# Half of the low-piece subtractions of an attention layer moved from VectorE to GpSimd

### What does this kernel compute?

```python
h = jnp.maximum(_layernorm(x, axis=-1), 0.0)
qkv = (h @ W_qkv).reshape(B, N, HEADS, 3, DIM_HEAD)
q, k, v = (jnp.transpose(qkv[..., i, :], (0, 2, 1, 3)) for i in range(3))
dots = jnp.einsum('bhid,bhjd->bhij', q, k) * scale
dots = jnp.where(m2, dots, -big)
attn = jax.nn.softmax(dots, axis=-1) * LA
attn = attn + LG * adj + LD * jnp.exp(-dist)
out = jnp.einsum('bhij,bhjd->bhid', attn, v)
x = x + jnp.transpose(out, (0, 2, 1, 3)).reshape(B, N, HEADS * DIM_HEAD) @ W_out + b_out
```

### What does the change do?

The low pieces of the even pair tiles stay on VectorE (stream L); those of the odd ones go to GpSimd (a new stream W). Each engine counts its own on a semaphore of its own, and those that wait for a low piece pick the semaphore by the tile's number. The orders of ScalarE, VectorE, GpSimd and TensorE are new; one set of them is shown (the other two are changed in the same way), the queue's order is as it was.

```diff
-    "L": ("A", tiles("low", PAIR_TILES)),
+    "L": ("A", [("low", k) for k in range(0, PAIR_TILES, 2)]),
+    "W": ("A", [("low_odd", k) for k in range(1, PAIR_TILES, 2)]),
...
-        "pool": ("KKKKGFFBBBBBFBFOOFOO"),
-        "act": ("VVEVEQHVEJQEHJJQJEEHEEHEFFZFGFEHZFQEEQHEQFEFFFHZBZEBBEFHFEBEBBHBEFBEFHBBBBEFEFHEEHFE"
-                "FFFFEHEEHFEFFBFEBHFBFEEFFHBBBBFOFFOOFFO"),
-        "dve": ("VMMIVMMVQIMVLQMMMILQIMMKKFKILBFFKMLMIMBMFBLBBIBBBBQMMQLFQFFFFFFMFILNMMIMBBFFLBMBBMIF"
-                "IBLFFMBMBBBLFFFFMFIFLNMBBBIBBBMLMBBIMBMLIFLMFMFFNIBFFBLFFLFFFFFFFFFNFBBFBBBBBBFF"),
-        "pe": ("VVSVSQVSJQJSJQKSJKKBFFZSKFPFBZFSPBQBQSPQPFFFFSZZSFBBFPSBBBFBBFSPFPFSPBBBBPSPFFFFSPFF"
-               "FSFBPFBFFPFBFFBFFPBBPPBFFBBBFF"),
+        "pool": ("KWKKKGFWFBWWBBWBBFWBWWFOOFOO"),
+        "act": ("VVVEEQHEEVQJHQJJEEHEEJFEFGEFHHFFEQEZHQFEEQHFFFBZZZFBBEEHFEEBBBBHBFBEEBHEFBFFBEHEEFHF"
+                "FFFEEHEEHFFBFFBEFEBHFFEFEBHBBBFOFOFOFFO"),
+        "dve": ("VMMVIMMIVQMMLVIQMMQMKIBMKFIKLFBFBMBMBKBFBLIMBMQBFIMQMFQFFFFFFNLIMMFIBMBMFBMBBBIMLIMF"
+                "BBBMBFFFFFIFFFMNMBLBBBBIBMMIBBBMLMFFMMFIFIBNFBFFLFFFFFFFFFFNBFBBFBBBBBFF"),
+        "pe": ("VVSVSQSVQJSQJBSJKKJKSFFBPFFBKBFQPSZQQSFPPFSFFZZZFBBSFPSBBBBBSFPPSFFFPBBBPSBFPFFFSPFF"
+               "FSFBPFBFPFFBBFFFFBBPPBPFBBFBFF"),
...
-        low_done = sem("low_done")
+        low_done = [sem(f"low_done{i}") for i in range(2)]
...
                     if part == 1:
-                        sp.wait_ge(low_done, b.nth(PAIR_TILES, k + 1))
+                        sp.wait_ge(low_done[n % 2], n // 2 + 1)
...
+            def low(b, k):
+
+                n = b.nth(PAIR_TILES, k)
+                pool.wait_ge(high_done, b.nth(PAIR_TILES, k + 1))
+                pool.tensor_tensor(pieces[:, n % PIECE_SLOTS, 1], rows[:, n % ROW_SLOTS],
+                                   pieces[:, n % PIECE_SLOTS, 0], ALU.subtract).then_inc(low_done[1], 1)
+
...
                 if e == 0 and b.nth(PAIR_TILES, k) >= ROW_SLOTS:
-                    dve.wait_ge(low_done, b.nth(PAIR_TILES, k) - ROW_SLOTS + 1)
+                    freed_by = b.nth(PAIR_TILES, k) - ROW_SLOTS
+                    dve.wait_ge(low_done[freed_by % 2], freed_by // 2 + 1)
...
                 dve.tensor_tensor(pieces[:, n % PIECE_SLOTS, 1], rows[:, n % ROW_SLOTS],
-                                  pieces[:, n % PIECE_SLOTS, 0], ALU.subtract).then_inc(low_done, 1)
+                                  pieces[:, n % PIECE_SLOTS, 0], ALU.subtract).then_inc(low_done[0], 1)
```

More of the change, by code:

```diff
@@ L557, in pair_exp @@
                 pool.tensor_tensor(th[:, t, :], th[:, t, :], adjb[:, t, :], ALU.mult).then_inc(pair_done, 1)
-            walk("pool", {("F", "ln0"): ln_scales("ln0", 0), ("F", "mask"): mask, ("F", "h0"): h0, ("B", "gexp"): gexp, ("A", "orow"): olow,
+            walk("pool", {("F", "ln0"): ln_scales("ln0", 0), ("F", "mask"): mask, ("F", "h0"): h0, ("B", "gexp"): gexp, ("A", "orow"): olow, ("A", "low_odd"): low,
                              ("F", "ln1"): ln_scales("ln1", 0), ("F", "ln2"): ln_scales("ln2", 0),
```

### Where does the old version spend its time?

The page is one execution under the profiler, slowest core; times in us unless marked ns, Lnnn a source line. Parts: engine busy times, 40 slices in busy tenths (PEclk is TensorE's granted clock), DMA queues, the critical chain, the costliest instruction groups (busy, mean ns, idle before and its releaser), DMA issues.

```text
span 2068.0 us, 46614 instructions
## 1 busy us (share of the span) xinstructions
PE 1876.4 (91%) x16542; PEld 1277.9 (62%) x16542; DVE 1628.1 (79%) x3852; ACT 1553.4 (75%) x3049; POOL 596.1 (29%) x605
## 2 busy tenths in 40 slices
PE   3378899999999999999999999999999999999766
PEld 2144567676666667666666667676666667666554
DVE  2548697989879797988979797988979797987822
ACT  1448687887978787887878787887878788796822
POOL 0102232324233233323324233323323233422221
PEclk9688999999999999999999999999999999999877
DMA  4016655656564555656564555665464555655520
GB/s 121 1 41 111 123 96 94 130 88 140 91 137 83 121 103 87 139 93 134 93 134 86 120 95 92 140 97 133 88 135 85 111 111 88 140 94 108 102 66 11
DMA packets 671988, 210.07 MB, mean 102 GB/s; under 512 B 634640, under 2 KB 654736, under 8 KB 671760
## 3 DMA queue, kind: packets, MB, share of 16 engines
q1 hardware_dynamic: 671760, 207.09, 52.5%
HBM read 47.62 MB, written 8.39 MB: 27 GB/s over the span
## 4 chain that ended last, share of the span: by engine, by line
PE 51%; DVE 25%; issue 11%; ACT 8%; POOL 3%; SPq 1%; DMA 1%; DVEq 0%; ACTq 0%; POOLq 0%
PE bank L1125 15%; PE bank L1181 6%; PE bank L1325 5%; DVE pieces L969 5%; DVE rows L955 5%; PE psS L1245 4%; PE psO L1263 4%; PE bank L1159 3%; PE bank L1199 3%; DVE stats L861 3%; PE bank L1209 2%; DVE nbias L962 2%; ACT rbuf L640 2%; PE bank L1174 2%; DVE deg L1007 1%
## 5 line engine op out<-in xcount | busy, mean ns | idle before, releaser
L702 ACT ACTIVATE rows<-rows,nbias,escale 128x512 f32<-128x512 f32 x512 | 412.9, 807 | 43.0 <-DVE nbias L962 43.0
L955 DVE CUSTOM_DVE_ANT_0 rows<-psS,mbias 128x512 f32<-128x512 f32 x512 | 341.3, 684 | 24.5 <-PE psS L1245 22.1
L969 DVE TENSOR_TENSOR pieces<-rows,pieces 128x1024 f16<-128x1024 f32 x256 | 340.1, 1328 | 11.2 <-ACT pieces L715 9.5
L715 ACT ACTIVATE pieces<-rows 128x1024 f16<-128x1024 f32 x256 | 270.0, 1055 | 3.8
L1263 PEld LDWEIGHTS psO<-vs,pt 128*128 128x128 f16 x6144 | 205.6, 98 | 65.9 <-issue 46.9
L1263 PE MATMUL psO<-vs,pt 128*128 128x64 f16 x6144 | 221.8, 194 | 5.9 <-DVE orow L982 5.3
L1245 PE MATMUL psS<-qk 64*128 64x512 f16 x1536 | 211.6, 381 | 3.9 <-DVE smax L955 2.8
L557 POOL TENSOR_TENSOR th<-th,adjb 128x512 f32<-128x512 f32 x64 | 98.7, 1573 | 325.0 <-ACT th L766 325.0
L1125 PE MATMUL bank<-cols,wqks 128*128 128x512 f16 x768 | 188.4, 386 | 3.0 <-DVE cols L941 3.0
L508 POOL TENSOR_TENSOR vpe<-moments,eps_tile 128x4 f32<-128x4 f32 x80 | 43.3, 541 | 507.8 <-DVE moments L870 507.8
L540 POOL TENSOR_TENSOR th<-th,adjb 128x512 f32<-128x512 f32 x64 | 94.9, 1493 | 178.2 <-ACT th L732 177.6
(11 more groups left out here) (182 smaller groups left out, 4140.6 us busy)
## 6 DMA issues: line engine op xcount, KB each, us to landing
rbuf<-in_adj_dram SPq DMA_DIRECT2D x16, 1024.0 KB, 6.3
adjb<-in_adj_dram SPq DMA_DIRECT2D x64, 256.0 KB, 3.7
xs<-in_x_dram SPq DMA_DIRECT2D x16, 512.0 KB, 4.4
pt<-pieces SPq DMA_TRANSPOSE x512, 3.2
out_dram<-hb SPq DMA_DIRECT2D x16, 512.0 KB, 3.2
th<-in_L_gnn_W_dram SPq DMA_DIRECT2D x2, 512.0 KB, 5.4
adjb<-in_L_gnn_W_qkv_dram SPq DMA_DIRECT2D x4, 256.0 KB, 6.3
mrow<-in_nodemask_dram SPq DMA_DIRECT2D x16, 64.0 KB, 7.3
```

The source lines that it names most:

```text
L702: act.activation(rows[:, slot, e, :], rows[:, slot, e, :], ACT.Exp, bias=nbias[:, slot, e:e + 1], scale=escale[:, b.slot, t:t + 1], accum_ ...
L715: act.activation(pieces[:, n % PIECE_SLOTS, 0], rows[:, n % ROW_SLOTS], ACT.Copy).then_inc(high_done, 1)
L955: dve.tensor_tensor_reduce(rows[:, slot, e, :], psS[b.nth(2 * PAIR_TILES, g) % 3][:], mbias[:, b.slot], 1.0, -3.4e38, ALU.add, ALU.max, sm ...
L969: dve.tensor_tensor(pieces[:, n % PIECE_SLOTS, 1], rows[:, n % ROW_SLOTS], pieces[:, n % PIECE_SLOTS, 0], ALU.subtract).then_inc(low_done, 1)
```

### How fast was the old version?

| what | value |
|---|---|
| time, median of 3 runs | 2064.35 us (2061.89 to 2066.87) |
| the profiled execution's own time | 2069.71 us |
| its span in the profile | 2068.0 us |
| TensorE busy | 1876.4 us (91%) |
| VectorE busy | 1628.1 us (79%) |
| ScalarE busy | 1553.4 us (75%) |
| GpSimd busy | 596.1 us (29%) |
| mean granted clock of TensorE | 0.967 |

### Faster or slower?

The kernel now needs 1.4% less time.

The changed kernel takes 2036.77 us (median of 4 runs, 2034.11 to 2037.36), the kernel before 2065.61 us beside it; the ratio is 0.9859 with a 95% interval of 0.9839 to 0.9878. It is 28.8 us faster; the forecast was 2035 us, between 2000 and 2075.

What follows compares the result with a forecast made beforehand. VectorE was taken as full in parts of each batch, with TensorE nearly full there. About 52 us off the path, less some 10 for contention and 10 to 15 for TensorE, left about 30 us gain: 2035 us, between 2000 and 2075.

Steps and rivals of the forecast that it cites:

- Half of the low halves' share of the chain, 52 us: VectorE's low-piece subtractions hold 5% of the chain of waits, 103 us; moving half takes about 52 us off the path.
- TensorE takes over in the same stretches: Where VectorE was full, around 960 to 987 and 1003 to 1014 us, nearly full TensorE takes back 10 to 15 us.
- Contention gives back some 10 us: GpSimd working beside VectorE draws out its subtractions, up to 2304 ns; 30 to 40 us allowed, some 10 on the path.
- Three slots of rows and pieces leave room: Moved pieces arrive about 0.75 us later, more when GpSimd is in another task; the slots absorb this.
- The new orders cannot be costed from rows: New task orders of all engines: no size given, they only widen the range.
- GpSimd's load: GpSimd gets 128 subtractions of 2082 ns, 267 us; its busy time becomes about 863 us, well under the span.

### Why was the prediction right?

The main cause: VectorE was the limit in part of each batch, and with half of the low-piece subtractions gone (340.1 to 156.1 us of its time) the chain there passes to TensorE; but that pays only together with orders of the tasks in which GpSimd's later pieces are not waited for. With the odd subtractions cut to 4 of 512 columns and the old orders kept, the kernel took 2018.20 us instead of 2063.49, so relief by itself is worth 45 us. With the full subtractions on GpSimd and the other engines' old orders it took 2097.77 us, and with the new orders but all subtractions on VectorE 2100.37 us: neither half of the change gained by itself in the form that was run, each was 35 to 37 us slower. Both together give 2036.77 us, 28.8 us less than before.

- *Half of the low halves' share of the chain, 52 us, comes off the path, and TensorE takes back 10 to 15 us of it.* Right in size: together that is some 40 us, and with the odd subtractions cut short in the old orders the kernel gained 45 us, both effects in one. The chain of waits was a good guide here, where the busy shares (TensorE 91%) would have said that there was almost nothing to gain.
- *TensorE takes over in the same stretches.* Right in direction: from 946 to 987 us every one of the larger entries of the chain is TensorE's, where VectorE, ScalarE and issue had them, and over the span TensorE's part rose from 51% to 72%. No run measured its 10 to 15 us alone.
- *Contention gives back some 10 us, and it draws out VectorE's subtractions.* The step that failed, in size and in place. With a full subtraction on GpSimd the changed kernel takes 2036.77 us; with GpSimd as late but with almost no data to move it takes 2003.12 us: 34 us, not 10. The reading behind it was right for the kernel before: its drawn-out subtractions, up to 2304 ns, all began beside a large instruction of GpSimd. But the new orders keep the two apart, and the remaining subtractions were not drawn out (the mean fell from 1328 to 1219 ns). Drawn out were the biases, tiny instructions that take 222 ns in the median and up to 2094 ns; one that took 1.83 us ended with a GpSimd subtraction that was under way. They sum to 97.2 us in the changed kernel and to 72.7 us in the run with little traffic, 24.5 us of VectorE's time, under the 30 to 40 us that the forecast allowed for it, where the kernels differ by 34 us. In the kernel before they already took 95.3 us, beside other work of GpSimd, so these 34 us are what the moved subtractions' traffic costs, and no growth of all contention from before to after.
- *Three slots of rows and pieces leave room for pieces that come 0.75 us later, and more when GpSimd is in another task.* Right for the new orders, wrong for the old. With almost no data in either, GpSimd's subtractions made as late as full ones cost 6 us over short ones in the new orders (2003.12 against 1997.34 us), a term that the sum put at nothing. In the old orders they cost 74 us over short ones on VectorE (2092.06 against 2018.20 us). In the old orders the row maxima wait 80 us in all for a row slot that GpSimd frees, in the new ones 21 to 22 us. The three slots were the same; with the old orders of the other engines GpSimd reaches some subtractions late: in the trace with the full subtraction one began 6.9 us after its high piece was ready, since a task before it waited for ScalarE. Some 70 of the 80 us belong to tiles that stood so behind another task of GpSimd, and some 8 us to one whose subtraction began at once.
- *The new orders cannot be costed from rows, and widen the range.* Fair, but the term was the largest of all. With full subtractions on GpSimd the new orders of TensorE, ScalarE and VectorE are worth 61 us (2097.77 - 2036.77); with short ones 21 us (2018.20 - 1997.34, the latter with the short ones on GpSimd).

So the total was right in part by luck, by errors that met. Told by the runs, one step after the other: 2063.5 - 45.3 (relief) - 20.9 (new orders with short subtractions) + 5.8 (lateness) + 33.7 (holding up) = 2036.8 us. The forecast had about -52 + 10 + 12 = -30 us, without the 21 us that the orders gave and with 24 us too little for contention. The terms depend on the order of the steps: taken through the old orders, with the new ones last, the same runs give -45.3 + 73.9 (lateness) + 5.7 (holding up) - 61.0 (new orders), so that the holding up is small where the row maxima wait for GpSimd anyway.

GpSimd's load was right within its parts: 128 subtractions of 2134 ns make 273.1 us, where 267 us were forecast. Its total is 803.9 us and not 863, because other instructions of it got shorter in the new orders: above all an addition of 128x4, from 541 to 201 ns, 27 us in all, and a power of 128x4, from 1193 to 1011 ns, 15 us.

On the holding up: a bias of 128x2 on VectorE that reads and writes SBUF took 1.83 us and ended with GpSimd's subtraction, where another took 0.23 us. The Trainium skill, in Advanced Engine Details and Errata (VectorE Performance Modes, Mode Summary), says that the second SBUF port of VectorE is shared with GpSimd, and that GpSimd's instructions and VectorE's in a two-port mode block each other; the trace agrees as far as the blocking goes. That the biases run in such a mode is shown by no run here. In GPSIMD Engine Reference (4.1 Engine selection) the Trainium skill gives about twice VectorE's time for an elementwise operation with two inputs on GpSimd; the trace has 2134 against 1219 ns, a factor of 1.75.

### What carries over to other kernels?

Work that moves to a slower engine brings one gain and two prices, and each can be run by itself: the relief (cut the moved work to a few columns where it is), the lateness (keep the other engine as long, but with little data), and the holding up (the full work). Before moving a task, look at what waits for its result next in each engine's fixed order, and at what stands before it in the order of the engine that gets it: with the other engines' old orders the move cost 35 us, with orders made for it the same move gained 29 us. Where GpSimd streams large tiles, look for small instructions on VectorE that are drawn out from 0.2 to 2 us, since a mean over a group hides them.

### What was not expected of the hardware?

A VectorE instruction with two numbers per partition was held up until a GpSimd subtraction ended (1.83 us against 222 ns in the median), while VectorE's row maxima, which read their scores from PSUM, took 672 to 693 ns in all 512 cases of the changed kernel, 20 of which began during a moved subtraction. It goes both ways and with VectorE's large instructions too, when they meet: with the full subtractions on GpSimd and the other engines' old orders, first GpSimd's timeline, then VectorE's:

```profile
987.42 2.06 POOL L531 TENSOR_TENSOR hz<-hrow,hz 128x1024 f16<-128x1024 f32 x1 [2.57 <-ACT hz L623]
989.44 3.34 POOL L532 TENSOR_TENSOR xs<-xs,hrow 128x1024 f32<-128x1024 f32 x1
992.86 2.36 POOL L534 TENSOR_TENSOR xs<-xs,b2row 128x1024 f32<-128x1024 f32 x1
```

```profile
988.02 2.54 DVE L978 TENSOR_TENSOR pieces<-rows,pieces 128x1024 f16<-128x1024 f32 x1
```

VectorE's low half takes 2.54 us where the median is 1.22 us: it began while GpSimd was in a subtraction and ended 1.08 us after that one, nearly its own undisturbed time. GpSimd's next instruction, a sum, takes 3.34 us where the one behind it, of the same shape, takes 2.36 us: 0.98 us more, near the 1.12 us for which VectorE's subtraction ran on beside it. The two that met here ran one after the other. In 14 of the 16 batches of this run a subtraction met the same GpSimd instruction, and took 2544 to 2560 ns.
